# Second attention of a fused block: shifts on ScalarE, weight quantising in later tiles, K and V inputs loaded during the experts

## The diff under test

The shift of both layer norms is formed on ACT in place of DVE: DVE now writes `nmean = -mean` right behind `eps` (so each tile has four counts on `stats` in place of three), and ACT multiplies it with `rstd`. The weights' loads, maxima, scales, rounding and widening move from steps 2 to 17 to steps 8 to 27, their store from 18 to 27, the transposing loads from 20 to 29. The row of `w_down` scales, formerly turned and copied by PE and ACT through `psW`, goes through DRAM by three DMAs. `wk`, `wv`, the doubled context and the biases are loaded in the expert stage, after its step SHARED + 4, into `stage`. Three small DVE preparations and `mask_high(0)` move from ahead of the steps to step 1, and the masks of later batches to later steps.

```diff
+def load_second(sp, d, env):
+
+    wk, wv, ctx2 = second_inputs(env["stage"])
+    done = env["kv_loaded1"]
+    sp.dma_start(wk, d["wk"][1]).then_inc(done, 16)
+    sp.dma_start(wv, d["wv"][1]).then_inc(done, 16)
+    for k in range(2):
+        sp.dma_start(ctx2[:, :, :, k * KEYS:(k + 1) * KEYS],
+                     d["ctxT"].rearrange("p m (b k) -> p m b k", b=B)).then_inc(done, 16)
+    sp.dma_start(env["bias1"][:, :, :], d["bias"][1]).then_inc(done, 16)
...
-            run([(0, load)], {2: [load_late], 18: [store_weights], 20: [turn_weights]})
+            def turn_row():
+
+                sp.wait_ge(ps_["w_scaled"], 3)
+                for m in range(DC):
+                    sp.dma_start(d["dsc"][0:1, m * P:(m + 1) * P].rearrange("o p -> p o"), pr["dsc"][:, m:m + 1]
+                                 ).then_inc(ps_["row_ready"], 16)
+                sp.wait_ge(ps_["row_ready"], 32)
+                sp.dma_start(drow[:, :], d["dsc"][0:1, :].to_broadcast([P, D])).then_inc(ps_["row_ready"], 16)
+            run([(0, load)], {1: [load_params], 2: [load_late], 8: [load_weights], 19: [turn_row], 27: [store_weights],
+                              29: [turn_weights]})
...
-            pe.wait_ge(ps_["loaded"], 96)
...
+            def minus_mean(nmean, rstd, shift, ready, done, used):
+                def body(i, par):
+                    act.wait_ge(ready, i + 1)
+                    if i >= 2:
+                        act.wait_ge(used, i - 1)
+                    nc.scalar.activation(shift[:, par, :], nmean[:, par, :], ACT.Copy, scale=rstd[:, par, :]).then_inc(done, 1)
+                return body
...
-            run([(7, exps), (6, copy_top), (4, x_high), (8, o_copy), (5, q_high), (3, normal_x), (10, normal_out)],
-                {3: [sigmoid], 7: [copy_row], 9: [round_weights(jobs[0:3])], 10: [round_weights(jobs[3:6])],
-                 11: [round_weights(jobs[6:9])], 12: [round_weights(jobs[9:12])], 13: [round_weights(jobs[12:13])],
-                 14: [round_weights(jobs[13:14])]})
+            run([(7, exps), (6, copy_top), (4, x_high), (3, minus_mean(nmean, rstd, shift, rstd_in, shift_in, xn_done)),
+                 (8, o_copy), (10, minus_mean(nmean2, rstd2, shift2, rstd_out, shift_out, xn4_done)), (5, q_high),
+                 (3, normal_x), (10, normal_out)],
+                {13: [sigmoid], 18: [round_weights(jobs[0:3])], 19: [round_weights(jobs[3:6])],
+                 20: [round_weights(jobs[6:9])], 21: [round_weights(jobs[9:12])], 22: [round_weights(jobs[12:13])],
+                 23: [round_weights(jobs[13:14])]})
...
-                {2: [mask_low(0)], 4: [mask_low(1)], 8: [mask_low(2)], 10: [mask_low(3)],
-                 14: [widen_weights(0)], 15: [widen_weights(1)], 17: [widen_weights(2)]})
+                {4: [mask_low(0)], 11: [mask_low(1)], 19: [mask_low(2)], 27: [mask_low(3)],
+                 22: [widen_weights(0)], 24: [widen_weights(1)], 26: [widen_weights(2)]})
...
-            def minus_mean(mv, rstd, shift, ready, done, free):
-                def body(i, par):
-                    dve.wait_ge(ready, i + 1)
-                    if i >= 2:
-                        dve.wait_ge(free, i - 1)
-                    nc.vector.scalar_tensor_tensor(out=shift[:, par, :], in0=mv[:, par, 0:1], scalar=-1.0,
-                                                   in1=rstd[:, par, :], op0=ALU.mult, op1=ALU.mult).then_inc(done, 1)
+                    nc.vector.tensor_scalar(nmean[:, par, :], mv[:, par, 0:1], -1.0, None, ALU.mult).then_inc(stats, 1)
                 return body
...
-            run([(3, minus_mean(mv, rstd, shift, rstd_in, shift_in, xn_done)),
-                 (10, minus_mean(mv2, rstd2, shift2, rstd_out, shift_out, xn4_done)),
-                 (2, weigh_first), (2, weigh_second), (2, moments(stats_in, stat, lambda i: (weighed, 2 * i + 2))),
-                 (2, mean(stats_in, stat, mv)), (2, eps(stats_in, mv)), (11, magnitude),
+            run([(2, weigh_first), (2, weigh_second), (2, moments(stats_in, stat, lambda i: (weighed, 2 * i + 2))),
+                 (2, mean(stats_in, stat, mv, shift_in)), (2, eps(stats_in, mv, nmean)), (11, magnitude),
...
-                {0: [mask_high(0)], 3: [weight_maxima(0), mask_high(1)], 4: [weight_maxima(1), sigmoid],
-                 5: [weight_maxima(2), weight_scales], 6: [weight_inverses], 7: [mask_high(2)], 9: [mask_high(3)]})
+                {1: [masks_first], 12: [weight_maxima(0)], 14: [weight_maxima(1), sigmoid], 15: [weight_maxima(2)],
+                 16: [weight_scales], 17: [weight_inverses], 10: [mask_high(1)], 18: [mask_high(2)], 26: [mask_high(3)]})
...
-            load_early(sp, 1, d, *early_inputs(stage), env["kv_loaded1"])
```

More of the change, by code:

```diff
@@ L146, in early_inputs, with second_inputs @@
     return room.take([P, size]), room.take([P, size]), room.take([P, DC, B * KEYS]), room.take([P, 3, l.nc_])
+def second_inputs(stage):
+    room = Room(stage[:, :, :].rearrange("p k c -> p (k c)"))
+    return room.take([P, DC, D]), room.take([P, DC, D]), room.take([P, DC, B, 2 * KEYS])
+def load_second(sp, d, env):
[7 more added lines that the diff above has]
+    sp.dma_start(env["bias1"][:, :, :], d["bias"][1]).then_inc(done, 16)
 def load_early(sp, L, d, wk, wv, ctxT, bias, loaded):
@@ L1033, in prepare_second @@
         "wq": sb("wq", [P, DC, D]), "wq16": sb("wq16", [P, DC, 2, D], F16), "wo": sb("wo", [P, DC, D]),
-        "ctx2": sb("ctx2", [P, DC, B, 2 * KEYS]), "sel": sb("sel", [P, 8 * P], F16), "mask": sb("mask", [P, 512], F16),
+        "sel": sb("sel", [P, 8 * P], F16), "mask": sb("mask", [P, 512], F16),
         "bqrow": sb("bqrow", [P, D]), "bq16": sb("bq16", [P, D], F16), "bv": sb("bv", [P, D]),
@@ L1039, in prepare_second @@
         "wint": sb("wint", [P, 2, IC, D], BF16), "wdint": sb("wdint", [P, DC, IC * P], BF16),
-        "sinv": sb("sinv", [P, 3, IC]), "dsc": sb("dsc", [P, DC]), "dscb": sb("dscb", [P, DC, P]),
+        "sinv": sb("sinv", [P, 3, IC]), "dsc": sb("dsc", [P, DC]),
         "clip": sb("clip", [P, 2]),
@@ L1062, in sem @@
             return ctx.enter_context(nc.semaphore(f"a1_{name}"))
-        wk, wv, ctxT, bias = early_inputs(env["stage"])
+        wk, wv, ctx2 = second_inputs(env["stage"])
+        bias = env["bias1"]
         wgu, wdT, srow, drow, cs, ident_bf = (env[n] for n in ("wgu", "wdT", "srow", "drow", "cs", "ident_bf"))
@@ L1074, in attention_second @@
         rstd, rstd2 = sb("rstd", [P, 2, 1]), sb("rstd2", [P, 2, 1])
+        nmean, nmean2 = sb("nmean", [P, 2, 1]), sb("nmean2", [P, 2, 1])
         shift, shift2 = sb("shift", [P, 2, 1]), sb("shift2", [P, 2, 1])
@@ L1115, in _, with load_params @@
         def _(sp):
[L1116 to L1123, removed]
+            def load_params():
+                sp.dma_start(pr["bv"][:, :], d["bv1"]).then_inc(ps_["loaded"], 16)
+                sp.dma_start(pr["wq"][:, :, :], d["wq1"]).then_inc(ps_["loaded"], 16)
+                sp.dma_start(pr["bqrow"][:, :], d["bqrow"]).then_inc(ps_["loaded"], 16)
+                sp.dma_start(pr["mask"][:, :], d["mask16"]).then_inc(ps_["loaded"], 16)
             def load(i, par):
@@ L1134, in load_late, with load_weights @@
                 sp.dma_start(bo_row[:, :], d["bo"]).then_inc(ps_["late_loaded"], 16)
+            def load_weights():
                 for g in range(2):
@@ L1157, in turn_weights @@
                 sp.dma_start_transpose(wdT[:, :, :], d["wdi"]).then_inc(ps_["w_turned"], 16)
-            run([(0, load)], {2: [load_late], 18: [store_weights], 20: [turn_weights]})
+            def turn_row():
[7 more added lines that the diff above has]
+                              29: [turn_weights]})
+            sp.wait_ge(ps_["row_ready"], 48)
             sp.wait_ge(ps_["w_turned"], 48)
@@ L1162, in _ @@
         def _(pe):
-            pe.wait_ge(env["kv_loaded1"], 64)
+            pe.wait_ge(env["kv_loaded1"], 80)
             for c in range(DC):
                 for m in range(DC):
-                    at = m * D + c * P
-                    last = nc.tensor.matmul(psE[:, c * 256:(c + 1) * 256], wk[:, at:at + P], ctxT[:, m, :],
+                    last = nc.tensor.matmul(psE[:, c * 256:(c + 1) * 256], wk[:, m, c * P:(c + 1) * P], ctx2[:, m, :, 0:KEYS],
                                             start=m == 0, stop=m == DC - 1)
             last.then_inc(ps_["kv_ready"], 1)
-            pe.wait_ge(ps_["loaded"], 96)
             for b in range(B):
                 for m in range(DC):
-                    last = nc.tensor.matmul(psS[:, b * D:(b + 1) * D], pr["ctx2"][:, m, b, :], wv[:, m * D:(m + 1) * D],
+                    last = nc.tensor.matmul(psS[:, b * D:(b + 1) * D], ctx2[:, m, b, :], wv[:, m, :],
                                             start=m == 0, stop=m == DC - 1)
                 last.then_inc(ps_["kv_ready"], 1)
[L1177 to L1183, removed]
             def transpose_x(i, par):
@@ L1273, in project @@
                     pe.wait_ge(ps_["late_loaded"], 48)
```

(73 more changed lines are left out.)

## The program it belongs to

```python
x = x + _L0_xattn_ref(_layernorm(x), ctx, ...)     # 8 heads of 64, swishmax
x = x + _L0_ffn_ref(_layernorm(x), ...)            # 8 experts, top 2, and one shared
x = x + _L1_xattn_ref(_layernorm(x), ctx, ctx, Wq, bq, Wk, bk, Wv, bv, Wo, bo)
x = x + _L1_ffn_ref(_layernorm(x), ...)            # 8-bit quantised gate, up and down

def _layernorm(x, axis=-1, eps=1e-05):
    m = jnp.mean(x, axis=axis, keepdims=True)
    v = jnp.var(x, axis=axis, keepdims=True)
    return (x - m) / jnp.sqrt(v + eps)

def _weight_fake_quant(w):
    scale = jnp.max(jnp.abs(w), axis=1, keepdims=True) / QMAX
    return jnp.clip(_ste_round(w / scale), -QMAX - 1.0, QMAX) * scale
```

## Baseline

| what | us |
| --- | --- |
| time, median of 3 (lowest, highest) | 1241.98 (1238.23, 1242.28) |
| time of the profiled execution | 1241.03 |
| its span | 1239.4 |
| PE busy in 940 to 980 us | 39.78 of 40 |
| PE busy in 1020 to 1060 us | 33.90 of 40 |
| DVE busy in 940 to 980 / 1020 to 1060 us | 35.36 / 36.08 of 40 |
| ACT busy in 1020 to 1060 us | 19.73 of 40 |
| POOL busy in 1020 to 1060 us | 24.89 of 40 |

### Profiler output for the unedited kernel

The page is one execution under the profiler, slowest core; times in us unless marked ns, Lnnn a source line. Parts: engine busy times, 40 slices in busy tenths (PEclk is TensorE's granted clock), DMA queues, the critical chain, the costliest instruction groups (busy, mean ns, idle before and its releaser), DMA issues. The chain is left out here.

```text
span 1239.4 us, 31771 instructions
## 1 busy us (share of the span) xinstructions
PE 1080.9 (87%) x9880; PEld 905.4 (73%) x9881; DVE 810.1 (65%) x1924; ACT 620.6 (50%) x1320; POOL 448.2 (36%) x586
## 2 busy tenths in 40 slices
PE   5688887599998799999999999997399988895967
PEld 4456665488887688888888888886298978782324
DVE  3699999386777354444454444452888889864958
ACT  1766676467776344333344333341155444434973
POOL 1467777106566000000000000001688866513656
PEclk8899999799999899999999999998699999996979
DMA  4245553437776211111111111114422622100003
GB/s 153 79 143 175 172 168 120 164 105 263 255 250 208 69 51 51 51 48 36 51 51 51 51 47 38 51 35 133 150 79 86 159 78 74 48 2 0 2 0 136
DMA packets 97963, 120.29 MB, mean 97 GB/s; under 512 B 15696, under 2 KB 86224, under 8 KB 97760
## 3 DMA queue, kind: packets, MB, share of 16 engines
q1 hardware_dynamic: 89696, 95.65, 25.1%
q0 software_dynamic: 7472, 22.20, 5.4%
q10 hardware_dynamic: 720, 1.47, 0.3%
HBM read 71.45 MB, written 46.73 MB: 95 GB/s over the span
## 5 line engine op out<-in xcount | busy, mean ns | idle before, releaser
L1800 PE MATMUL e_psH<-e_xT,W_all 128*128 128x256 f16 x2640 | 302.0, 275 | 5.8 <-ACT e_h L1849 5.6
L1816 PE MATMUL e_psY<-W_all,e_h 128*128 (+1 forms) x2640 | 297.0, 273 | 0.0
L1800 PEld LDWEIGHTS e_psH<-e_xT,W_all 128*128 (+1 forms) x2640 | 257.8, 99 | 37.9 <-issue 4.5
L1816 PEld LDWEIGHTS e_psY<-W_all,e_h 128*128 128x128 f16 x2640 | 257.7, 98 | 30.5
L1849 ACT ACTIVATE e_h<-e_psH,e_b 128x256 f32<-128x256 f32 x440 | 182.5, 471 | 107.0 <-DVE e_h L1950 53.9
L1365 POOL MEMSET a_top<- 128x256 f32 x1 | 0.3, 313 | 453.3 <-POOLq L1600 453.3
L1838 ACT ACTIVATE e_xT<-e_psX 128x1024 f16<-128x1024 f16 x55 | 56.3, 1023 | 208.3 <-PE e_psX L1786 200.2
L1952 DVE TENSOR_TENSOR e_h<-e_h 128x512 f16<-128x512 f32 x220 | 153.7, 698 | 7.6
L1950 DVE CAST e_h<-e_h 128x512 f16<-128x512 f32 x220 | 95.0, 432 | 89.1 <-ACT e_h L1849 83.6
L1961 DVE SCALAR_TENSOR_TENSOR e_y_out<-e_psY,e_b 128x256 f32<-128x256 f32 x110 | 41.5, 418 | 134.8 <-PE e_psY L1816 134.3
L1357 ACT ACTIVATE a_pT<-a_psE 128x1024 f32<-128x1024 f32 x32 | 32.8, 1024 | 99.5 <-PE a_psE L1257 99.5
(11 more groups left out here) (232 smaller groups left out, 1919.3 us busy)
## 6 DMA issues: line engine op xcount, KB each, us to landing
stage<-in_w SPq DMA_DIRECT2D x36, 512.0 KB, 4.5
e_x_in<-xs_dram SPq DMA_DIRECT2D x55, 256.0 KB, 2.7
y_dram<-e_y_out SPq DMA_DIRECT2D x55, 256.0 KB, 2.2
xs_dram<-zero SPq DMA_DIRECT2D x32, 312.0 KB
a_x_in<-in_x SPq DMA_DIRECT2D x32, 128.0 KB, 2.0
a_x_res<-in_x SPq DMA_DIRECT2D x32, 128.0 KB, 2.2
x_dram<-a_x_out SPq DMA_DIRECT2D x32, 128.0 KB, 3.1
xs_dram<-a_xs SPq DMA_DIRECT2D x32, 128.0 KB, 1.7
```

The costliest lines, as they stand in the source:

```text
L1800: last = nc.tensor.matmul(psH[u][:, k * SLOT:(k + 1) * SLOT], flatW[:, bass.ds(e * 4096 + ((m * 2 + wh) * 1024 + f * P), P)], xT[:, par, ( ...
L1816: last = nc.tensor.matmul(psY[par][:, r * D:(r + 1) * D], h16[:, par, hh, f * SLOT + r * P:f * SLOT + (r + 1) * P], flatW[:, bass.ds(e * 4 ...
```

## Expected

In the second attention's full pipeline VectorE was taken to set the period. Terms 3 + 3 - 4 + 3 gave 5 us off, upside near 12; it took 7, so 1235 us, 8 times in 10 between 1225 and 1244.

## On the chip

Slower: a run takes 1.3% more time than it did.

The kernel became slower: 1255.67 us (median of 4, 1253.47 to 1258.07) against 1240.11 us before; ratio 1.0129, 95% interval 1.0101 to 1.0158.

A forecast was written before the change was run, and what follows sets the result against it.

The forecast's parts named there:

- Earlier start, 3 us for the inputs and 3 us for the maxima: Start of the second attention: inputs loaded in the expert stage win 3 us, weights' maxima leaving the filling pipeline 3 us.
- The maxima come back in steps 12 to 15, where VectorE is nearly full, and cost 4 us: Second attention, steps 12 to 15: the weights' maxima, taken out of the filling pipeline, return there and cost 4 us.
- The shifts off VectorE: Second attention's full pipeline: period near 6.9 us where it was 7.41, in more steps; 3 us of 12 gained.
- ScalarE's two multiplications: Second attention: ScalarE, half idle, takes the two small multiplications without moving the end.
- The other side: Second attention: slow period stays, starts ten steps earlier; maxima and DRAM row in full pipeline; 1250 us; slower 0.13.
- The row through DRAM: Second attention: named only in the case for 1250 us, as lying in the full pipeline; no size of its own.

## Review

### Why the prediction was wrong

The prediction was 1235 us, 7 us faster, from a sum of terms that gave 5; the kernel became 15.6 us slower.

**The main cause.** The new places of the work for the weights and the masks, and the row of scales sent through DRAM. With load, maxima, rounding, masks and store back at their early steps and the row back on TensorE, all else as changed, the time fell by 23.6 us, from 1255.67 to 1232.06 us; the load is 4.5 of that, the maxima and scales 9.2, the rest 9.9 together. The cost comes in two ways. One is direct: between the maximum of the first tile and that of the last, VectorE spends 5.9 us more on maxima and scales, 3.7 more on masks and 9.4 more idle, 4.7 of it waiting for gathers. The other is a change of phase. At each stall of VectorE (3.87 us for a gather behind the late weight load, then maxima of 1.48 us and more) GpSimd, which had been running behind, catches up. In the kernel before it is behind until 996 us, and its bias addition falls where VectorE needs nothing of it; in the kernel after it has caught up at 904 us, twelve steps earlier. From then on its addition, in some steps with masks and widenings right behind it, holds VectorE's two-input weighing in 16 of 24 steps. A plain step then takes 7.03 us in place of the 6.26 that it takes unheld (6.41 in the kernel before), and steps with extra work 7.3 to 9.5. Holds of the weighings take 19 us in all, against 12 us of holds on shifts and a weighing before. With the addition left out of the changed kernel, and no work taken from VectorE, the time fell by 15.9 us to 1239.74. How much that would gain in the kernel before was not measured.

**Earlier start, 3 us for the inputs and 3 us for the maxima: right.** The first maximum came 9.0 us earlier. As the stage itself began 2.4 us earlier (GpSimd's first instruction in it), 6.6 us were won in it. The maxima's part was 2.1: from VectorE's last expert instruction to the first maximum it is 33.2 us with the load early and the maxima late, and 35.3 with both early.

**The maxima come back in steps 12 to 15, where VectorE is nearly full, and cost 4 us: the step that failed.** The forecast weighed the late weight work as 3 us won at the start against 4 lost later, and gave no price to the late load, the masks, rounding and widening, or the row through DRAM. All of these together cost 23.6 us net. The maxima with their scales alone cost 9.2: their own instructions took 6.4 us of VectorE, as the scales and the small rows count too, and what they did to GpSimd's phase was not in the price.

**The shifts off VectorE: right in kind.** The period in the held state was forecast near 6.9 us and was 7.03; as forecast, the weighing now meets the addition. The forecast kept a gain of 3 us. Alone in the kernel before, the move took the time from 1240.45 to 1235.6 us, and in the changed kernel from 1259.93 to 1255.67, so 4.9 and 4.3 us. It also expected more steps in the held state, but looked at the length of one held step and not at what decides how many steps are held, which is GpSimd's backlog; and it held the bias addition to be all that the weighing could meet, where one weighing took 3.56 us beside the addition and two masks. So over the 31 steps the weighings and negations of the kernel after take 54.8 us, and the weighings and shifts before took 51.2. ScalarE's two multiplications were not priced alone; with only the shifts moved, VectorE's waits for ScalarE went from 2.9 to 3.9 us.

**The other side was named, with its time: 1250 us.** It had the held period start ten steps earlier, and the catching up did come twelve steps earlier. But it kept 7.41 us for a held step, which was 7.03, and its other cost was the same 4 us for the maxima. The load, the masks and the gathers' waits were in neither side, so that its number came near is in part luck.

**The row through DRAM was mentioned and not priced.** With the weight work early it cost 18.4 us (1250.47 against 1232.06, from the two groups of runs). In the changed kernel its store holds SyncE's queue for 7.6 us; its share there was not measured alone.

**What the half clock cost was not isolated.** TensorE ran near 0.5 (1.2 GHz) in four stretches of about 10 us. With the masks early there were two and the time was the same (1256.35); with the shifts back on VectorE also less of it, and the time was 1259.93. So it is not the main cause. In two steps (from 937.3 and from 1001.9 us), in or right behind such a stretch, VectorE waits 1.2 and 1.9 us for TensorE and ScalarE. The Trainium skill, "TensorE: Matmul & The Clock Gate", Part 1, says the gate knows half and full rate only, by how busy the engine has lately been; the trace agrees, with 0.50 or 1.00 in 40 of the 50 stretches of 5 us from 880 to 1130 us, and the other ten where the level changes.

### What to carry to other kernels

Work moved out of a filling pipeline into a full one costs at least its own length on the engine that sets the period, and can cost more through the phase that it gives to another engine: before moving it, look at who waits for whom, and from when on. When a two-input VectorE instruction shows more than one length in a trace, list what GpSimd ran in the long cases; an instruction that holds another costs by where it falls and not by its length. A handful of 4-byte elements through DRAM, awaited on a queue that also feeds the pipeline, is no small thing.

### What the runs showed of the hardware

- A waiting VectorE instruction does not get its turn between GpSimd instructions that follow one another: one weighing of 0.48 us took 3.56 us (922.99 us) while three ran through.
- With the addition gone, a weighing beside a gather's issue takes 0.48 us (1063.88, gather issue 1063.42 to 1064.37); in the kernel after, the first weighing, beside the same kind of issue but with the addition next in line, takes 0.83 to 0.93. Without the addition, a first weighing with a widening traced to start right behind that issue took 1.86 us. Why a weighing is held before the traced start of the instruction that follows was not found.
- Storing 2 x 128 elements of 4 bytes kept a queue waiting for 7.6 to 8.7 us; gathers issued in the 22 to 25 us around it took 5.4 to 5.5 us to land in the median, against 3.2 us between 960 and 1060 us in the kernel before.
- Leaving GpSimd's addition out of the changed kernel made the program 15.9 us faster, though GpSimd was not the bottleneck and only waited longer (23.6 us for VectorE's statistics between 900 and 990 us in place of 17.6).
